# Cross-attention steps on 8 Trainium2 cores: both last value groups behind the next step's first score group, with keys, maxima, drain and turns reordered

**Profile.** One profiled execution on the slowest core, in us unless ns is written; L12 is line 12 of the kernel. 1 busy time (PEld: TensorE's weight loads), 2 busy tenths in 40 slices (PEclk: granted clock), 3 DMA queues, 4 the chain that ended last, 5 costly groups with the idle time before them and its releaser, 6 DMA issues.

```text
span 521.4 us, 11943 instructions; the slowest of 8 cores (515.6 to 521.4 us)
## 1 busy us (share of the span) xinstructions
PE 472.8 (91%) x4738; PEld 404.5 (78%) x4738; DVE 348.9 (67%) x488; ACT 339.3 (65%) x499; POOL 322.8 (62%) x352
## 2 busy tenths in 40 slices
PE   7897999888979988999999899999989988999897
PEld 6797998766857767888888788887867866888776
DVE  3795777664777666767677666767777657667335
ACT  2685787551757665766767576676757665767763
POOL 4434998461747554767669876868657553754541
PEclk9998999995899989999999999999999989999999
DMA  7964004200000000000000000000000000000000
GB/s 158 143 121 86 1 1 109 64 3 0 3 0 1 1 1 2 2 1 2 1 1 3 1 2 1 2 2 1 1 1 1 2 1 1 2 1 1 2 2 20
DMA packets 15794, 9.79 MB, mean 19 GB/s; under 512 B 11260, under 2 KB 14460, under 8 KB 15740
## 3 DMA queue, kind: packets, MB, share of 16 engines
q1 hardware_dynamic: 15308, 8.90, 8.4%
q10 hardware_dynamic: 432, 0.14, 0.2%
HBM read 8.77 MB, written 0.26 MB: 17 GB/s over the span
## 4 chain that ended last, share of the span: by engine, by line
PE 54%; DVE 15%; issue 12%; ACT 9%; POOL 8%; DMA 1%; POOLq 0%; SPq 0%; DVEq 0%; ACTq 0%
PE psO L668 16%; DVE mx L1213 6%; PE psS L549 5%; PE psB L605 5%; PE psA L605 5%; PE psM L668 3%; PE psB L693 3%; DVE XL L1259 3%; ACT XH L1049 2%; POOL XL L1688 2%; PE psA L580 2%; ACT K2H L993 2%; ACT osum L1034 2%; PE psA L520 2%; DVE osb L1265 1%
## 5 line engine op out<-in xcount | busy, mean ns | idle before, releaser
L1688 POOL TENSOR_TENSOR XL<-XF,XH 124x1024 fp32r<-124x1024 f32 x64 | 164.8, 2576 | 93.7 <-ACT XH L1049 91.8
L1213 DVE TENSOR_REDUCE mx<-psS 128x2 f32<-128x804 f32 x128 | 127.1, 993 | 78.7 <-PE psS L549 78.7
L1259 DVE TENSOR_TENSOR XL<-XF,XH 124x1024 fp32r<-124x1024 f32 (+1 forms) x48 | 76.1, 1586 | 12.3 <-ACT XH L1049 12.3
L1048 ACT ACTIVATE XF<-psB 124x1024 f32<-124x1024 f32 (+1 forms) x56 | 54.4, 971 | 45.7 <-PE psB L605 45.0
L1048 ACT ACTIVATE XF<-psA 124x1024 f32<-124x1024 f32 (+1 forms) x56 | 54.3, 970 | 38.1 <-PE psA L605 37.5
L549 PE MATMUL psS<-K2H,qH 64*128 64x402 f32 x256 | 53.9, 398 | 21.6 <-DVE mx L1213 9.5
L668 PE MATMUL psO<-XH,cvH 64*97 64x512 f32 x208 | 68.8, 404 | 4.7 <-DVE osb L1265 4.7
L668 PE MATMUL psM<-XH,cvH 60*97 60x512 f32 (+1 forms) x208 | 69.5, 408 | 0.0
L668 PE MATMUL psO<-XL,cvH 64*97 64x512 f32 x208 | 67.0, 396 | 2.0 <-POOL XL L1688 2.0
L668 PE MATMUL psM<-XL,cvH 60*97 60x512 f32 (+1 forms) x208 | 67.1, 396 | 0.0
L668 PE MATMUL psO<-XH,cvL 64*96 64x512 f32 x208 | 66.8, 395 | 0.0
(11 more groups left out here) (245 smaller groups left out, 1274.7 us busy)
## 6 DMA issues: line engine op xcount, KB each, us to landing
c_in<-in_ctxN SPq DMA_DIRECT2D x2, 558.0 KB
wvo<-in_wo SPq DMA_DIRECT2D x1, 512.0 KB, 13.1
raw_b<-in_wqT SPq DMA_DIRECT2D x2, 256.0 KB, 10.3
raw_b<-in_wkT SPq DMA_DIRECT2D x4, 128.0 KB, 7.0
raw_b<-in_wkT SPq DMA_DIRECT2D x8, 64.0 KB, 4.4
raw_a<-in_wo SPq DMA_DIRECT2D x2, 256.0 KB, 5.4
wqk<-in_wp SPq DMA_DIRECT2D x1, 512.0 KB, 4.4
cA_in<-in_ctxT SPq DMA_DIRECT2D x2, 200.5 KB
```

Source lines behind the costliest of these rows:

```text
L1048: nc.scalar.activation(group_of(XF[b], g), src, ACT.Exp).then_inc(f.exp_done, 1)
L1213: nc.vector.tensor_reduce(mx[:, :, :].rearrange("p (h t) c -> p h t c", h=2)[:, :, c % NT, c // NT], halves(psS)[:, :, 0:SW], AX.X, ALU.ma ...
L1259: nc.vector.tensor_tensor(lo, full, f32(hi), ALU.subtract).then_inc(f.pl_rdy, 1)
L1688: nc.gpsimd.tensor_tensor(lo, full, f32(hi), ALU.subtract).then_inc(f.pp_rdy, 1)
```

**Timings so far.**

| what | value |
|---|---|
| time, median of 3 runs | 523.26 us (522.45 to 524.91) |
| the profiled execution: its own time | 523.42 us |
| its span, first to last instruction, on core 6, the slowest | 521.4 us |
| spans of the 8 cores | 515.6 to 521.4 us |
| mean granted TensorE clock of the cores | 0.971 to 0.987 |
| busy on core 6: TensorE | 472.8 us, 91% |
| VectorE | 348.9 us, 67% |
| ScalarE | 339.3 us, 65% |
| GpSimd | 322.8 us, 62% |

**Reference program.**

```python
def _attn(x, ctx, Wq, Wk, Wv, Wo, bo):
    q = (x @ Wq).reshape(b, n, HEADS, DHEAD)      # n = 256, 16 heads of 64
    k = (ctx @ Wk).reshape(b, m, HEADS, DHEAD)    # m = 256 (self) or 1601 (cross)
    v = (ctx @ Wv).reshape(b, m, HEADS, DHEAD)
    sim = jnp.einsum('bihd,bjhd->bhij', q, k) * scale
    attn = jax.nn.softmax(sim, axis=-1)
    out = jnp.einsum('bhij,bjhd->bihd', attn, v).reshape(b, n, INNER)
    return out @ Wo + bo

h = _ln(x, g1, be1);  x = _attn(h, h, Wq1, Wk1, Wv1, Wo1, bo1) + x
h = _ln(x, g2, be2);  x = _attn(h, context, Wq2, Wk2, Wv2, Wo2, bo2) + x
h = _ln(x, g3, be3);  y = h @ Wp + bp
a, gate = y[..., :512], y[..., 512:]
x = a * gelu(gate) @ W2 + b2 + x
```

**Modification.** In a cross step the value groups 5 and 6 of the step before both come right behind the first score group, ahead of the second. The first key half of step s+2 is projected between the score groups 5 and 6 and no longer at the step's end, and the value product of group 4 closes the step. The 8 maxima stand at other places, the first one behind the values of groups 5 and 6. The copy of psO into osb is made by VectorE (`join_values`) and no longer by ScalarE (`o_out`). GpSimd takes the low parts of groups 0, 1, 3 and 4 (before: 0, 1, 3 and 5, the last one a step late). The two transposes inside cross steps go to a ring buffer and no longer to psS. In the self steps the weight products run value weights first and in eight steps in a row; the first keys of the cross part are projected one step earlier; one of its early maxima moves from behind the last self step to two steps ahead of it; and `project_k(f2, 1, 0)` moves behind the first cross scores. The loads of the value and output weights and of the context come ahead of those of the query and key weights.

```diff
--- before.py
+++ after.py
@@ -245,9 +245,10 @@
                    [(t, k0) for k0 in (0, HALF, HALF - SW, M - SW) for t in range(NT)])
         assert len(f2.groups[-1]) == 1 and SC == 4 and SW == JW
 
-        maxima_at = {"S0": 0, "S1": 1, "K1": 2, "S2": 3, "S3": 4, "V1": 5, "V2": 6, "S5": 7}
+        ff = FeedForward(sem)
+        maxima_at = {"V5": 0, "K1": 1, "V0": 2, "S3": 3, "V1": 4, "V2": 5, "S5": 6, "V3": 7}
         assert sorted(maxima_at.values()) == list(range(f2.C)) and f2.G == 7
-        POOLED, OWN = (0, 1, 3, 5), (2, 4, 6)
+        POOLED, OWN = (0, 1, 3, 4), (2, 5, 6)
 
         THIRD = (HALF + 2) // 3
         THIRD += THIRD % 2
...
@@ -274,14 +277,21 @@
                 ring_of["keys", step, j] = len(ring)
                 ring.append((f2.k_lo, key_count(step, j)))
 
-        ring_keys(1, 0)
         for step in range(NS):
             ring_scores(step, 0)
+            if step == 0:
+                ring_keys(1, 0)
             ring_scores(step, 1)
             ring_keys(step + 1, 1)
-            for g in range(2, f2.G):
-                ring_scores(step, g)
+            ring_scores(step, 2)
+            ring_scores(step, 3)
+            if step in turned_at:
+                ring_of["turned", step] = len(ring)
+                ring.append(turned_at[step])
+            ring_scores(step, 4)
+            ring_scores(step, 5)
             ring_keys(step + 2, 0)
+            ring_scores(step, 6)
 
         def low_done(gg):
 
...
@@ -301,18 +310,17 @@
         TURNED = 3
         PREP2 = NP + 2
         FIRSTQ = PREP2 + 2
-        PREPF = NP + 2
-        KEYS = (NP + 3, NP + 4, NP + 5)
+        KEYS = (NP + 2, NP + 3, NP + 4)
         SECONDQ = NS - 2
         PREPC = NP - 2
         SPLIT = [TURNED + i for i in range(f2.G)]
 
-        products = [(i // (H // WG), i % (H // WG)) for i in range(2 * H // WG)]
-        later_products = dict(zip([s for s in range(2, NP + 3) if s != TURNED], products))
-
-        places = [(NS - 2, "end"),
+        products = [(n, r) for n in (1, 0) for r in range(H // WG)]
+        later_products = dict(zip(range(2, NP + 2), products))
+
+        places = [(NS - 3, "end"), (NS - 2, "end"),
                   (NS - 1, "scores"), (NS - 1, "products"), (NS - 1, "values"), (NS - 1, "end"),
-                  (NS, "products"), (NS, "values"), (NS, "last")]
+                  (NS, "products"), (NS, "values")]
         early_max = {place: i for i, place in enumerate(places)}
         assert len(places) == f2.C and len(later_products) == len(products)
         assert not set(KEYS) & set(later_products)
...
@@ -815,33 +829,32 @@
                         max_scores(f, s + 1, maxima_at[place])
 
                 score_tiles(f, s, 0)
-                maxima("S0")
-                if s >= 1:
-                    values(f, s - 1, f.G - 2)
+                if s == 0:
+                    project_k(f, 1, 0)
+                else:
+                    values(f, s - 1, 5)
+                    values(f, s - 1, 6)
+                maxima("V5")
                 score_tiles(f, s, 1)
-                maxima("S1")
-                if s >= 1:
-                    values(f, s - 1, f.G - 1)
                 if more:
                     project_k(f, s + 1, 1)
-                if s in (2, PREPF + 2):
-                    pe.wait_ge(f.s_used, f.C * (s + 1) + maxima_at["K1"])
-                    if s == 2:
-                        prepare(f, 1, tbank)
-                        pe.wait_ge(f.hT_rdy, 2)
-                    else:
-                        ff_transpose(0, tbank)
-                        pe.wait_ge(ff.h_rdy, 1)
                 maxima("K1")
-                for g in range(2, f.G):
+                for g in range(2, 6):
                     score_tiles(f, s, g)
                     maxima("S%d" % g)
-                    if g == (f.G - 1 if more else 3):
+                    if not more and g == 3:
                         side_products(f, s)
                     values(f, s, g - 2)
                     maxima("V%d" % (g - 2))
+                    if g == 3 and s in turned_at:
+                        ring_free(ring_of["turned", s])
+                        (prepare if s == 2 else ff_transpose)(*((f, 1) if s == 2 else (0,)), turn_bank(s))
                 if s + 2 < NS:
                     project_k(f, s + 2, 0)
+                score_tiles(f, s, 6)
+                if more:
+                    side_products(f, s)
+                values(f, s, 4)
 
             def ff_transpose(b, bank):
 
...
@@ -920,13 +933,11 @@
             self_values(f1, NS - 1, 1, 0)
             early_maxima(NS, "values")
             self_values(f1, NS - 1, 1, 1)
-            early_maxima(NS, "last")
 
             pe.wait_ge(cst_pool, 4)
             pe.wait_ge(wprod_sb, 2 * H // WG)
             project_o(f1, NS - 1, 1, 0)
             project_o(f1, NS - 1, 1, 1)
-            project_k(f2, 1, 0)
             turn_max(f2, 0)
             for s in range(NS):
                 cross_step(f2, s)
...
@@ -1050,16 +1061,9 @@
 
             def o_out(f, s):
 
+                act.wait_ge(f.av_done, s + 4)
+                act.wait_ge(f.op_ps, 2 * (s + f.L) + 1)
                 w = f.DV + 1
-                if f.n == 1:
-                    act.wait_ge(f.av_done, s + 4)
-                    act.wait_ge(f.op_ps, 2 * (s + f.L) + 1)
-                else:
-                    act.wait_ge(f.av_done, f.G * (s + 1))
-                    if s == 0:
-                        act.wait_ge(f1.op_ps, 2 * (NS + f1.L) + 1)
-                    else:
-                        act.wait_ge(f.op_ps, s)
                 nc.scalar.activation(osb[0:w, :], psO[0:w, :], ACT.Copy).then_inc(f.o_sb, 1)
 
             def prepare(f, b, par, bank):
...
@@ -1106,30 +1110,34 @@
 
                 more = s + 1 < NS
                 exps(f, s, 0)
+                if s == 0:
+                    key_high(f, 1, 0)
                 exps(f, s, 1)
-                if s >= 1:
-                    o_out(f, s - 1)
                 if more:
                     key_high(f, s + 1, 1)
+                exps(f, s, 2)
+                exps(f, s, 3)
+                if not more:
+                    cross_divided(f, s - 1)
                 if s == 2:
-                    prepare(f, 1, 1, tbank)
+                    prepare(f, 1, 1, turn_bank(s))
                     prepare_high(f, 1, 1)
-                if s == PREPF + 2:
-                    ff_turned(0)
-                for g in range(2, f.G):
-                    exps(f, s, g)
-                    if not more and g == 3:
-                        cross_divided(f, s - 1)
+                elif s in turned_at:
+                    ff_turned(0, turn_bank(s))
+                exps(f, s, 4)
+                exps(f, s, 5)
+                if s + 2 < NS:
+                    key_high(f, s + 2, 0)
+                exps(f, s, 6)
                 if more and s >= 1:
                     cross_divided(f, s - 1)
                 if s + 2 < NS:
                     q_high(f, s + 2, slot(f, s + 2))
-                    key_high(f, s + 2, 0)
-
...
@@ -1260,8 +1266,14 @@
 
             def join_values(f, s):
 
+                dve.wait_ge(f.av_done, f.G * (s + 1))
+                if s:
+                    dve.wait_ge(f.op_ps, s)
+                else:
+                    dve.wait_ge(f1.op_ps, 2 * (NS + f1.L) + 1)
+                w = f.DV + 1
+                nc.vector.tensor_copy(osb[0:w, :], psO[0:w, :]).then_inc(f.o_sb, 1)
                 dve.wait_ge(f.o_sb, s + 1)
-                w = f.DV + 1
                 nc.vector.tensor_tensor(osb[0:w, :], psM[0:w, :], osb[0:w, :], ALU.add).then_inc(f.o_sum, 1)
 
             def denominators(f, s):
...
@@ -1377,39 +1389,42 @@
                         for c in cc:
                             chunk_max(f, s + 1, c)
 
-                maxima(0, 1, 2)
+                if s == 0:
+                    key_low(f, 1, 0)
                 if s >= 1:
                     join_values(f, s - 1)
+                maxima(0, 1)
                 if s == 1:
                     prepare_xn(f, 1)
                 if s == PREPF + 1:
                     ff_norm(0)
                 if more:
                     key_low(f, s + 1, 1)
-                maxima(3, 4)
+                maxima(2, 3)
                 cross_low(f, s, 2)
                 if s == 0:
                     prepare_stats(f, 1)
+                if s == PREPF:
+                    ff_stats_of(0)
+                if not more:
+                    denominators(f, s - 1)
+                maxima(4, 5)
                 if s == 2:
                     prepare_low(f, 1, 1)
-                if s == PREPF:
-                    ff_stats_of(0)
                 if s == PREPF + 2:
                     ff_turned(0)
-                if not more:
-                    denominators(f, s - 1)
-                maxima(5, 6, 7)
+                maxima(6, 7)
                 if more:
                     join_max(f, s + 1)
-                cross_low(f, s, 4)
```

(51 more changed lines are left out.)

**After the run.** Faster: a run takes 2.6% less time than it did.

The changed kernel took 509.25 us (median of 4 runs, 508.77 to 510.35) beside 522.86 us for the kernel before (522.03 to 524.91). The ratio is 0.9737, with a 95% interval of 0.9703 to 0.977: 13.8 us faster, between 12.0 and 15.5. The profiled execution took 508.94 us; its slowest core was core 5 with a span of 507.0 us, and the eight spans lie between 503.7 and 507.0 us.

The account below looks back on a forecast made before the run. It took TensorE, busy nine tenths of the span, to bound the cross steps, with small seam waits to win. 523.3 - 7.5 (keys) - 3.3 (drain) - 1.5 (self to cross) + 3.3 (give-back) = 514.3 us, range 507 to 521.5 us.

Parts of the forecast that it names:

- TensorE's small waits at the seams between cross steps: Between cross steps: two of TensorE's waits go, 7.5 us for rounded keys and 3.3 us for the drained sum.
- the three largest sums of waits: TensorE's waits, 180 to 480 us: 6.1 us for rounded keys, 5.5 us for VectorE's maxima, 2.7 us for the drained sum.
- The keys: Cross steps: key half projected before the last score group, copies done long before a maximum reads them; 7.5 us over 16 steps.
- The drain: Cross steps: drain of 0.60 and 0.68 us hidden before the first new value product, though VectorE does both parts; 3.3 us.
- The give-back: Cross steps: less work between eighth maximum and turn of the maxima, one more VectorE copy; 0.2 us a step, 3.3 us lost.
- Between self and cross part: At 144 to 148 us: one maximum and one key projection less ahead of the first scores; 1.5 us won.
- The half clock: From 124 to 128 us: the half clock expected to stay, with some us either way.
- The forecast of slower: Cross steps: VectorE's drain and end-of-step chain make TensorE wait 0.9 us a step, 14 us, giving 525 us; slower 0.13.

**Why the time was forecast well and its causes were not.**

The prediction gave 514.3 us, 507 to 521.5 us, and faster; 509.25 us were measured. That the forecast held is luck. The sum took 12.3 us off, 10.8 of them for TensorE's small waits at the seams between cross steps, and gave 3.3 us back. The seams brought nothing: the step from a vanished wait to a shorter cross step failed. The gain came from two places that the prediction had not priced.

**The main cause in the cross part: two transposes.** Twice, in cross steps 2 and 12, TensorE transposed a normalized input into psS, the bank of the maxima, and waited in its own order until ScalarE had read it. The two visible waits were 1.5 us each, but the two steps took 27.9 and 28.0 us where plain ones took 22.5 us. ScalarE and VectorE ran out of work behind the first wait, and TensorE waited another 1.7 us in step 2 for a maximum that stood behind VectorE's low part of the result. In all it was idle for 4.1 us there, against 1.0 us in a plain step, and the mean granted clock of both steps was 0.94. The change puts these transposes into a ring buffer, later in the step. With only that done to the kernel before, no wait of TensorE for the result, and VectorE's low part moved behind a maximum, the two steps fell to 23.2 to 23.3 us, with TensorE idle for 1.1 to 1.2 us at a clock of 1.00, and the time fell by 7.9 us (ratio 0.9849, 0.9807 to 0.9891). The prediction had only the three largest sums of waits and left out the two of 1.5 us; even had it taken them, it would have priced them at 3 us. Which part of the gain is the bank's, which the later place's and which the low part's was not tried.

**The main cause in the self part: the load of the context.** GpSimd waited 8.4 us for the context in self step 3, with the staging of later query weights behind it. On the slowest core TensorE stood still for 3.15 us, and the granted clock behind that was 0.69 and 0.89 for two stretches of 4 us. The prediction read no row of the self steps ahead of 124 us and named the new load order nowhere. With the loads and weight products alone in the new order, the last self value product started 5.0 us earlier (116.0 us against 121.0 us; 115.2 us with the whole change). With the loads left alone and GpSimd's splits one step later, it started 3.5 us earlier. So most of the gain here is GpSimd's wait with other work in line behind it, shown from two sides. In time the new loads alone gave 3.1 us (ratio 0.994, 0.9917 to 0.9964).

**The two together are the whole result.** The kernel before with only these two pieces took 509.5 us, ratio 0.9758 (0.9714 to 0.9802), against 0.9737 (0.9703 to 0.977) for the change. The rest of the change is not told apart from nothing in the time. From the first to the last cross value product it seems to cost a little: 361.0 us with it, 359.1 us with the two pieces alone, one execution each.

**The keys, forecast at 7.5 us: no gain against the old order.** The forecast let the first key half of the step after next be projected earlier, so that TensorE no longer waits for its rounded copy. That wait, 6.1 us in 300 us, did vanish. A plain step stayed at 22.5 us. What failed is the step from a vanished wait to a shorter step. TensorE's idle time in a plain step was 1.0 us before and 1.0 us after, and only the engine that it waits for changed: the waits for the maxima rose from 5.5 to 10.3 us in these 300 us, those for exponentials from none to 3.6 us. In the new order the early keys do hold up the rest: with them put back at the step's end the changed kernel took 526.59 us, and TensorE then waited 0.8 us a step for the reduction ahead of the transposition of the maxima.

**The drain, forecast at 3.3 us: hidden, as said, and again no gain.** The drain is the copy and sum of the two value banks, for which a step's first value product waited. The first value product of a step no longer waits. VectorE's two drain operations of 0.69 us now stand ahead of the step's first maximum, and TensorE waits 0.36 us for it. Putting that reduction ahead of the drain cut the waits for the maxima from 10.3 to 5.7 us, raised those for exponentials from 3.6 to 11.2 us and left the time at 509.83 us.

**The give-back, forecast at 3.3 us: mis-sized.** (At its 0.2 us a step, 16 steps make 3.2 us.) It was all of the 10.8 us of keys and drain, by the plain steps of 22.5 us before and after. Its first stated cause, too little work between the eighth maximum and the transposition of the maxima, is there in one wait of 0.8 us between 180 and 480 us. The second, one more copy on VectorE, shows in the waits for the first maximum behind the drain, but the time stayed when that maximum was put first. What takes the gain back is thus not one wait.

**Between self and cross part, forecast at 1.5 us: about 0.4 us.** On cores that kept the full clock this stage took 11.5 to 11.6 us before and 11.2 us after. The term rested on a misread stretch: 144 to 148 us, where TensorE was busy for 1.91 of 4 us, lies inside the first cross step, whose first value product had started at 137.0 us. TensorE stood still there for 2.33 us, for a maximum.

**The half clock, forecast to stay: open.** On the slowest core before, the granted clock was 0.50 from 124 to 128 us, between self and cross part. Three cores ran this stage then at 0.57 to 0.64 and took 14.2 to 15.1 us, among them the slowest; after, the lowest was 0.63, with 14.0 us. With only the transposes moved six of eight cores had 0.57 to 0.65 there, with the loads as well two, with only GpSimd's splits later four. It comes and goes from core to core in one execution, costs 3.5 us where it falls, and since the slowest core sets the time it blurs every comparison here by up to that. That the change has less of it isn't shown.

**What sets 22.5 us in a plain step is not settled.** Three orders of the seam gave 22.4 to 22.5 us with different waits; in cross step 4 TensorE was busy for 21.4 to 21.5 us and idle for 1.0 to 1.2 us in each. One order gave 23.4 us, with 21.6 us busy and 1.8 us idle. So over nine tenths of a plain step TensorE is busy, and why the idle time doesn't fall below 1.0 us isn't shown.

**The forecast of slower, 525 us by VectorE's chain at the step's end,** did not come, though with the key half back at the step's end TensorE did wait 0.8 us a step there, and the kernel took 526.59 us.

**What to carry to other kernels.**

A small wait in a tightly coupled loop of four engines is worth what the period shrinks by, not what the row says: compare the lengths of plain and odd steps first, because a step that is 5 us longer than its neighbours holds a larger and surer gain than 0.6 us of wait in each of sixteen. When a change bundles many edits, price every hunk, also those in stages that look settled; a load's place in the queue matters as soon as an engine waits for it with other engines' work behind it in its own order. A wait put down to "issue" is worth following back to the engine that had just finished something the instruction reads.

**What the runs showed of the hardware.**

Waits of TensorE cost more than themselves where the granted clock fell behind them. On the slowest core before, TensorE was busy for 1.62 us from 44 to 48 us, and the granted clock was 0.69 and 0.89 in the two stretches of 4 us behind that. On cores 4 and 5 it was busy for 2.39 and 2.47 us there, and the clock stayed at 1.00. After, it was 1.00 on all eight. In the two cross steps with a transpose the mean clock was 0.94 on the slowest core before, and 1.00 with the transposes moved.

VectorE's low part kTL (128x256, both inputs in SBUF) takes 0.42 us in the self part and 2.61 us in cross step 2 before. It started at 192.90 us, beside a GpSimd subtraction that ran from 192.80 to 195.24 us, and ended 0.27 us behind it:

```profile
192.80 2.44 POOL L1688 TENSOR_TENSOR XL<-XF,XH 124x1024 fp32r<-124x1024 f32 x1 [4.07 <-ACT XH L1049]
```

After, it took 2.32 us beside such a subtraction (186.44 to 188.83 us), and 1.72 us in the kernel before with the loads and the transposes moved; there, too, it ended 0.3 us behind the subtraction. The Trainium skill, page "SBUF — State Buffer", section "SBUF: two separate sides", states that VectorE operations with two SBUF inputs and GpSimd operations that read SBUF take an exclusive lock on a shared pair of ports, and whichever comes second is blocked until the first is done; these rows agree. So a 0.42 us operation ahead of a maximum on VectorE took 1.7 to 2.6 us in a step where GpSimd was busy.
